# First state copied by ScalarE, later queries by ScalarE and GpSimd, in a Mamba-style scan kernel on eight cores

### What is the reference?

```python
proj = x @ in_proj_w.T
gate, hbc, dt = jnp.split(proj, [I, I + CD], axis=-1)
hbc = silu(causal_conv(hbc, conv_w) + conv_b)      # 4 taps per channel
hs, B, C = jnp.split(hbc, [I, I + G * N], axis=-1) # B: keys, C: queries, 8 groups of 128
...
Y_diag = jnp.einsum('bclhn,bcshn,bhcls,bcshd->bclhd', Cc, Bc, Lmat, Xc)
states = jnp.einsum('bclhn,bhcl,bclhd->bchdn', Bc, decay_states, Xc)
Y_off = jnp.einsum('bclhn,bchdn,bhcl->bclhd', Cc, states_prev, state_decay)
y = (Y_diag + Y_off) + D[:, None] * X
```

### What was edited?

In slots 1 to 15 ScalarE, not VectorE, copies the first state; ScalarE does it between the decay exponentials of head s and that head's tanh. For groups 4 to 7, ScalarE adds one to the tanh in slot 4k+2, and GpSimd multiplies by `ub` at the end of its slot 4k+3, ahead of the mask. VectorE did both in one instruction after its first tap of slot 4k+3.

```diff
@@ scalar, group_tanh
-                if m and gq < FIRST - 1:
+                if m and gq != FIRST - 1:
                     last.then_inc(q["c_tanh"], 1)
-                    act.wait_ge(q["c_tanh"], gq + 1)
+                    act.wait_ge(q["c_tanh"], gq + (gq < FIRST))
                     last = nc.scalar.activation(thx[:, m, :], thx[:, m, :], ACT.Identity, bias=1.0)
@@ scalar, scan_slot, ahead of the tanh of head s
+                if h1 and s < BY_DVE:
+                    n = h1[0]
+                    since("py", n - 1)
+                    since("rc_step", 3 * n)
+                    act.wait_ge(q["ps"], n + 1)
+                    nc.scalar.activation(St[:, n % 2, 0:P], bank[4][:, 0:P], ACT.Copy).then_inc(q["rc_step"], 1)
@@ vector, group_step
-                if gq >= G or r == 0:
-                    return
-                if r == 3:
-                    if d == 1:
-                        queries(gq)
+                if gq >= G or r in (0, 3):
                     return
@@ vector, state(c)
+                        if c == 0 and s < BY_DVE:
+                            return
@@ gpsimd, end of scan_slot
                         nc.gpsimd.tensor_tensor(sqa[:, k % 2, :], sqa[:, k % 2, :], ysq[:], ALU.add)\
                             .then_inc(q["sq_add"], 1)
                 if s % 4 == 3 and FIRST + s // 4 < G:
+                    first_queries(FIRST + s // 4)
                     mask(FIRST + s // 4)
```

More of the change, by code:

```diff
@@ L2304, in mask, with first_queries @@
                     .then_inc(q["c_cbm"], 1)
+            def first_queries(gq):
+                pool.wait_ge(q["c_th"], 2 * gq + 2)
+                nc.gpsimd.tensor_tensor(CT[:, gq, :], thx[:, 1, :], ub(gq, 1), ALU.mult).then_inc(q["c_queries"], 1)
             def scan_slot(s):
@@ L2363, in scan_slot @@
                 if s % 4 == 3 and FIRST + s // 4 < G:
+                    first_queries(FIRST + s // 4)
                     mask(FIRST + s // 4)
-            def first_queries(gq):
-                pool.wait_ge(q["c_th"], 2 * gq + 2)
-                nc.gpsimd.tensor_tensor(CT[:, gq, :], thx[:, 1, :], ub(gq, 1), ALU.mult).then_inc(q["c_queries"], 1)
             first_queries(0)
```

### What does the profiler show before the change?

How to read it: one execution, slowest core, us unless ns; L and a number is a source line. 1 busy time by engine, 2 the same in 40 slices (tenths; PEclk the granted TensorE clock), 3 DMA queues, 4 the chain that set the end, 5 groups by cost and what they waited for, 6 DMA issues and landing times.

```text
span 420.8 us, 8443 instructions; the slowest of 8 cores (413.8 to 420.8 us)
## 1 busy us (share of the span) xinstructions
PE 378.6 (90%) x2848; PEld 272.6 (65%) x2890; DVE 361.9 (86%) x761; ACT 280.2 (67%) x654; POOL 278.6 (66%) x292
## 2 busy tenths in 40 slices
PE   6878789999999999799999999989797999868797
PEld 2454657767767767587878677868454455637666
DVE  2798989899999999998999889998766996898845
ACT  1279889989989988698879879892042122685531
POOL 1517456986986985897998688979598544900500
PEclk9989999999999999999999999999999999998779
DMA  7953214322235433271449952400295000020000
GB/s 170 295 179 56 77 60 65 95 84 84 68 101 69 84 100 66 48 138 60 99 110 298 227 103 53 123 2 0 79 288 196 16 0 2 0 56 5 2 2 12
DMA packets 21124, 37.58 MB, mean 89 GB/s; under 512 B 3925, under 2 KB 10325, under 8 KB 20314
## 3 DMA queue, kind: packets, MB, share of 16 engines
q1 hardware_dynamic: 21082, 37.05, 34.4%
HBM read 36.64 MB, written 0.40 MB: 88 GB/s over the span
## 4 chain that ended last, share of the span: by engine, by line
PE 54%; DVE 23%; DMA 8%; ACT 6%; issue 6%; POOL 2%; SPq 1%; DVEq 0%; ACTq 0%; POOLq 0%
PE bank L523 19%; PE bank L613 6%; PE bank L691 5%; PE bank L658 4%; DMA w<-in_w 4%; PE bank L700 4%; DMA csb<-csd 3%; PE bank L648 3%; DVE ug L1710 3%; DVE OH L2129 3%; DVE u L1810 2%; PE bank L472 2%; DVE yv L1836 2%; DMA x_sb<-in_x 2%; PE bank L840 1%
## 5 line engine op out<-in xcount | busy, mean ns | idle before, releaser
L523 PE MATMUL bank<-hTs,wA 128*128 128x512 bf16 x352 | 85.8, 379 | 4.2 <-DVE u L1810 2.0
L1810 DVE SCALAR_TENSOR_TENSOR u<-bank,chn,u 128x511 f32<-128x511 f32 (+2 forms) x96 | 71.5, 744 | 1.4
L523 PEld LDWEIGHTS bank<-hTs,wA 128*128 128x128 bf16 x384 | 37.5, 98 | 38.4 <-issue 2.0
L2336 POOL TENSOR_TENSOR yb<-yv,gs 128x512 f32<-128x512 f32 x31 | 39.6, 1278 | 15.6 <-DVE yv L1836 15.6
L613 PE MATMUL bank<-wB,yb 128*128 128x256 bf16 x384 | 48.6, 275 | 0.6 <-issue 0.6
L2354 POOL TENSOR_TENSOR yb<-yb 128x512 bf16<-128x512 f32 x31 | 32.7, 1054 | 23.5 <-ACT ysq L1350 18.7
L613 PEld LDWEIGHTS bank<-wB,yb 128*128 128x128 bf16 x384 | 37.0, 97 | 6.6 <-issue 0.7
L1325 ACT ACTIVATE rel<-csb,cs 128x128 f32<-128x128 f32 x128 | 41.3, 417 | 0.0
L691 PE MATMUL bank<-Mm,xbuf 128*128 128x128 f32 x256 | 34.8, 279 | 3.9 <-DVE yv L1836 3.6
L2342 POOL TENSOR_TENSOR xbuf<-CT,Em 128x384 f32<-128x384 f32 x32 | 34.0, 1063 | 2.5 <-ACT Em L1322 2.5
L2328 POOL TENSOR_TENSOR wA<-wA 128x512 bf16<-128x512 f32 x31 | 32.7, 1056 | 2.7 <-DMA wA<-in_win 2.7
(11 more groups left out here) (305 smaller groups left out, 931.4 us busy)
## 6 DMA issues: line engine op xcount, KB each, us to landing
wA<-in_win SPq DMA_DIRECT2D x32, 256.0 KB, 5.7
csb<-csd SPq DMA_DIRECT2D x32, 256.0 KB, 4.9
wB<-in_wob SPq DMA_DIRECT2D x8, 512.0 KB, 4.3
w<-in_w SPq DMA_DIRECT2D x2, 1664.0 KB, 13.8
w<-in_w SPq DMA_DIRECT2D x1, 2048.0 KB, 12.9
sS<-cd SPq DMA_DIRECT2D x1, 1280.0 KB, 7.7
wbr<-in_wbc SPq DMA_DIRECT2D x1, 1024.0 KB, 10.9
yb<-in_wmod SPq DMA_DIRECT2D x4, 256.0 KB, 9.1
```

The costliest lines, as they stand in the source:

```text
L523: last = nc.tensor.matmul(out, wpart(a, kt), hpart(c, kt), start=n == 0, stop=n == 5)
L1810: nc.vector.scalar_tensor_tensor(out=u[:, n % 2, d:S], in0=bank[0][:, 0:S - d], scalar=chn[:, hid, 3 - d:4 - d], in1=u[:, n % 2, d:S], op0 ...
L2336: nc.gpsimd.tensor_tensor(yb[:, n % 8, :], yv[:, n % 2, :], gs[:, n % 4, :], ALU.mult)\
```

### What were the times without the change?

| What | Value |
| --- | --- |
| time, median of 3 runs | 422.4 us |
| the profiled execution's own time / its span on the slowest core | 422.61 us / 420.8 us |
| span of the eight cores | 413.8 to 420.8 us |
| TensorE (PE) busy | 378.6 us, 90% |
| VectorE (DVE) busy | 361.9 us, 86% |
| ScalarE (ACT) busy | 280.2 us, 67% |
| GpSimd (POOL) busy | 278.6 us, 66% |
| chain that ended last | PE 54%, DVE 23%, DMA 8%, ACT 6% of the span |

### Did it help?

Change in run time: +7.3%.

The kernel takes 453.5 us after the change (median of 4 runs), against 422.2 us before it in the same comparison: a ratio of 1.073, with a 95% interval of 1.071 to 1.076. That is 31.3 us more.

What follows compares the result with a forecast made beforehand. TensorE's matmuls were taken to bound slots 1 to 15; its four waits for GpSimd's queries summed to 3 x 6.3 + 3.6 = 22.5 us, so 422.4 + 22.5 = 445 us, range 438 to 451 us.

Steps and rivals of the forecast that it cites:

- TensorE and not VectorE sets the pace of slots 1 to 15: Slots 1 to 15: waits chain through TensorE's matmuls; the 1.40 us taken from VectorE in four slots frees a non-bounding engine.
- the queries come about 4.8 us after ScalarE's squares: End of GpSimd's slot: 1.04 + 1.19 us, then sum and product at 1.28 us each; queries done about 108.0 us.
- the saving on VectorE would not bring the squares forward: VectorE's earlier taps would bring the squares forward, but ScalarE's added state copy and pass of one take about as much.
- TensorE then waits 6.3 us in each of four slots: Slots 3, 7, 11 and 15: TensorE waits in order, standing from 101.8 to 108 us, about 6.3 us.
- 2.67 us of the last stall come back: After slot 15: VectorE catches up during the new stall, replacing a 2.67 us wait, so that stall costs 3.6 us net.
- a stall costs what it waits: The four stalls, summed as waiting alone: 3 x 6.3 + 3.6 = 22.5 us.
- a drop of the clock in the gaps: In the stalls' gaps: a clock drop would make the stall larger; no size given.

### Why was the prediction wrong?

The main cause of the measured outcome: GpSimd makes the queries as the last thing of its slot but for the mask, so that TensorE, and behind it ScalarE and VectorE, stands for 5.9 us in each of slots 3, 7, 11 and 15 (23.7 us in all), and after each of these waits TensorE runs at half clock, about 2.7 us more each (10.7 us in all). With the product moved ahead of `yb` in the same GpSimd slot the whole change cost 0.3% instead of 7.3%.

The direction and the mechanism of the wait were right. The size was not: 445 us with a range to 451 us was forecast, and it took 453.5 us. Step by step:

- That TensorE and not VectorE sets the pace of slots 1 to 15, so that the work taken from VectorE gives nothing there: right in what it says of the time, too wide in its reason. VectorE's busy time fell by 8.4 us, and the copies alone moved to ScalarE gave a ratio of 0.9998. But the chain of waits of before does go through VectorE in slots other than 3, 7, 11 and 15 (its taps from 114.05 us on, up to the matmuls at 118.05 us), and TensorE waited 2.8 us in four times for taps of the group, before and after alike.
- That the queries come about 4.8 us after ScalarE's squares, because the low half, two weight rows and the sum of squares stand ahead of them: right. From the start of the low half (111.29 us) to the end of the product (115.91 us) it was 4.6 us.
- That the saving on VectorE would not bring the squares forward, as ScalarE's added work takes it back: right in the outcome; the two sides of it were not measured apart. From the start of `yv` to the end of the squares it was 5.4 us before (97.74 to 103.16 us) and 5.3 us after (105.96 to 111.21 us).
- That TensorE then waits 6.3 us in each of four slots (its own terms add up to 6.2 us): nearly right, 5.93 us.
- That 2.67 us of the last stall come back, since TensorE waited for VectorE in slot 16 anyway: right. TensorE's waits for `yv` fell from 3.6 to 1.0 us.
- That a stall costs what it waits: this step failed. The sum priced the matmuls behind each wait as in the kernel before, at a granted clock of 1.00; a drop of the clock in the gaps was named as a way to a longer time and given no term. The trace shows 0.50 for the 5 us after the wait, and the product of keys and queries took 2.04 or 2.05 us behind each of the four. The missing term is 2.04 + 2.56 + 0.85 us where 0.89 + 1.29 + 0.60 us had stood, 2.7 us a stall.

The sum with that term: 23.7 + 10.7 - 2.6 = 31.8 us, against 31.3 us measured. Without it, 21.1 us, where 22.5 us was forecast. The term was tried by itself: with 27 unneeded matmuls put into each of the four waits, which kept TensorE busy and its clock at 1.00, the kernel was 4.96% slower than before, 20.9 us, and not 7.3%.

The trace of before held this term, outside the rows that the prediction reads. In slot 16 TensorE waited 2.67 or 2.68 us for `yv` on every core. On the slowest core, number 4, the clock stayed at 1.00. On core 7 it was 0.50 for the 3 us that follow (174.4 to 177.4 us). The same eight matmuls behind the same wait, on core 4 and on core 7:

```profile
174.00 1.13 PE L691 MATMUL bank<-Mm,xbuf 128*128 128x128 f32 x8 [2.67 <-DVE yv L1836]
...
174.37 2.05 PE L691 MATMUL bank<-Mm,xbuf 128*128 128x128 f32 x8 [2.67 <-DVE yv L1836]
```

Six of the eight cores (all but 4 and 5) had the half clock after this wait; after each of the four waits of 5.93 us in the kernel after, all eight had it. From these matmuls to the first of line 465 it took 2.93 us on core 4 and 4.56 us on core 7, so a price of 1.6 us a stall could have been read beforehand: with it 22.5 becomes 29 us, an estimate from these two rows.

The Trainium skill, TensorE: Matmul & The Clock Gate, section "HAM oscillation — how this bites in real kernels", tells of a kernel in which a wait for data after each piece of matmul work brings the half clock back, so that its price is paid every time. Here some 35 us of work lie between two stalls, and the trace agrees that each pays its own price, in all four.

### What carries over to other kernels?

When work moves to another engine, its place in that engine's order matters more than its duration: look for who waits for it first, and put it where the engine stands idle anyway (here 1.6 us ahead of `yb`), not at the end of the slot behind work that hangs on third engines. And a new wait of TensorE has two prices, the wait and the slower matmuls behind it. Take the second from the waits that the trace already has, on every core and not on the slowest alone: here the same wait of 2.67 us left the clock at 1.00 on two cores and brought it to 0.50 on six. Where no wait is as long as the new one, widen the range upwards by that price.

### What did the runs show of the hardware that was not expected?

Matmuls that nobody needs made a stalled kernel faster: 108 of them, each 0.215 us, took 2.4% off, since the clock stayed at 1.00 and the 5.8 us that they filled in each of the four slots were idle anyway.

VectorE's query product took 1.40 us in slots 4k+3 of the kernel before, and the same instruction on the same shape took 0.68 us for group 3, at 46 us, where GpSimd stood idle. In the timeline of slot 7 of before it started 0.43 us into GpSimd's `yb` product (98.63 to 99.91 us) and ended 0.55 us after it; GpSimd's next product, of two inputs as well, took 1.45 us there and 1.01 us in the kernel after, where VectorE's is gone. The Trainium skill, SBUF — State Buffer, section "SBUF: two separate sides", says that a VectorE instruction with two SBUF inputs and a GpSimd instruction lock a common pair of ports against each other for the whole instruction; the trace agrees in the order and the rough size of these durations, and no run here isolated it. So moving the product off VectorE frees GpSimd by 0.44 us in those slots, which here paid for nothing, since GpSimd then waited for the squares.
